# Depthwise stage: one fp32 matmul for each tap block, in place of three products of fp16 halves

## The chip, the cores and the metric

The kernel runs on one core of one Trainium2 chip. The metric is the device time of one execution in microseconds (us); lower is better.

## What is computed

Four layers follow each other on an array of 4 x 128 x 128 positions and 128 channels. Only the first one is touched here. Its part that matters:

```python
x = x + conv(_gn(x), A_kernel, B_kernel, gate_A_kernel, gate_B_kernel, W_out, b_out, 8)
...
gate_B = jax.nn.sigmoid(ifft_real(gB_f[None] * x_f))
b_spatial = ifft_real(B_f[None] * x_f)
b_t = b_spatial * gate_B
```

So each channel of the group-normalised image is convolved, circularly, with two 7 x 7 kernels of its own (a gate and a value kernel); the sigmoid of the one multiplies the other, and a logarithm of sigmoids follows. Each group of four channels is normalised over one image.

## The kernel before

`stage_depthwise` computes this for 128 channels in 32 *quads* of four channels (a quad is one normalisation group, `QUADS`, `GROUP`). The image of one channel and batch lies as 8 x 8 patches: the 64 positions of a patch and two neighbouring patch rows fill the 128 partitions, and 512 columns (4 batches x 8 x 16 patches) are the moving operand. The convolution becomes a product with a 128 x 64 block of taps (`vt`, read from DRAM already laid out). Output rows of even patches come from the tile `xe`, those of odd patches from `xo`, in which the two halves of the partitions are exchanged (turned): `xo[0:64]` is copied from `xe[64:128]` by a DMA of SP (`turned`, L482), `xo[64:128]` from `xe[0:64]`, one patch row further, by two VectorE copies (`shifted`, L735). The product with `xe` writes partitions 0 to 63 of a PSUM bank and that with `xo` partitions 64 to 127; the two stand next to each other in TensorE's program.

The products are made of fp16 halves. Normalised rows and taps are scaled by 64 and split in a high and a low fp16 part, and three products (high x high, high x low, low x high) are summed. For one quad the steps are:

- GpSimd normalises the four batches into `xn` (`norm`, L529, four instructions at L538).
- ScalarE rounds `xn` to the high half (`high`, L596, two instructions) and the taps to theirs (`high_taps`, L601); GpSimd subtracts for the low half (`split`, L526, two instructions); VectorE makes the taps' low half (`low_taps`, L730).
- SP and VectorE turn the high half and, later, the low half into `xo`.
- TensorE (`channel`, L561) makes 24 matmuls for a channel: 2 kernels x 2 column shifts `dc` x 3 products x 2 halves `xe`, `xo`.
- ScalarE takes the sigmoid of the gate (`gate`, L618), VectorE multiplies it with the value (`value`, L751); ScalarE's `tail` (L626) and `logs` (L635, with a table load each way) and VectorE's `softplus` (L760) follow one quad later, and ScalarE stores (`store`).

The order on each engine is written out by hand and semaphores join the engines. `xe`, `xo`, the halves of the taps `v` and `vt` have two slots, `xn` has one, PSUM has four banks for gates and four for values, so channel c waits for `value(c - 4)` (`bt_done`). VectorE also gathers the statistics of quads ahead (`stat`, L683) and, four times in the loop (before quads 2, 8, 16 and 24: `coefs_in`, at q = 0, 6, 14 and 22), turns them into coefficients with a small averaging matmul that stands before the fourth channel of the quad (`average`, L555). In the last seven quads it adds `near` (L775).

Of the kernel before, what the change touches and what calls it, by code (L numbers as in the profile page):

```python
# [8 lines left out]
F16 = mybir.dt.float16  # L9
# [6 lines left out]
P = 128  # L16
# [151 lines left out]
def stage_mix(nc, x_mix, hf, w_out, b_out, raw, gsum, ka, coef0, x1, stats1):  # L168
# [5 lines left out]
    with n.stack:  # L174
# [43 lines left out]
        with nc.Block() as block:  # L218
# [80 lines left out]
            def _(dve):  # L299
# [37 lines left out]
                link(nc.vector.tensor_scalar(v[:, 5, 0, 0, 0:B], co[:, :, 1], gsum[:, :], 1.0 / SA, ALU.mult, ALU.mult))  # L337
                link(nc.vector.tensor_scalar(v[:, 5, 0, 1, 0:B], co[:, :, 0], 1.0 / SA, None, ALU.mult))
# [68 lines left out]
def stage_depthwise(nc, x_quads, x_near, taps, kga, coef0, hf, raw, gsum):  # L407
# [4 lines left out]
    with n.stack:  # L412
        xq = n.sb("xq", [P, RING, B, GROUP, SR, SKP])
        xn = n.sb("xn", [P, GROUP, B, SR, SKP])
        xe = n.sb("xe", [P, 2, 2, GROUP, B, SR, SKP], F16)
        xo = n.sb("xo", [P, 2, 2, GROUP, B, SR, SKP], F16)
        vt = n.sb("vt", [P, 2, GROUP * KEYS])
        v = n.sb("v", [P, 2, 2, GROUP, 2, 2, PATCH], F16)
# [20 lines left out]
        (xn_done, hi_done, lo_done, o_ready, v_high, v_ready, gate_done, val_done,  # L439
# [3 lines left out]
                "xn_done", "hi_done", "lo_done", "o_ready", "v_high", "v_ready", "gate_done", "val_done", "sig_done",  # L443
# [16 lines left out]
        def flat(tile, s, hl, half):  # L460
            return tile[:, s, hl, 2 * half:2 * half + 2, :, :, :].rearrange("p c b r k -> p (c b r k)")

        def fresh(half):
            return xn[:, 2 * half:2 * half + 2, :, :, :].rearrange("p c b r k -> p (c b r k)")

        with nc.Block() as block:
            @block.sync
            def _(sp):
# [4 lines left out]
                def load_v(q):  # L473
                    sp.dma_start(vt[:, q % 2, :], taps[q, :, :]).then_inc(v_in[q % 2], 16)
# [7 lines left out]
                def turned(q, hl):  # L482

                    sp.wait_ge(hi_done if hl == 0 else lo_done, 2 * q + 2)
                    sp.dma_start(xo[0:HALF, q % 2, hl, :, :, :, :].rearrange("p c b r k -> p (c b r k)"),
                                 xe[HALF:P, q % 2, hl, :, :, :, :].rearrange("p c b r k -> p (c b r k)")
                                 ).then_inc(a_in[q % 2], 16)
# [12 lines left out]
                turned(0, 0)  # L500
                turned(0, 1)
                for q in range(STARTS[2], RING):
                    load_x(q)
                for q in range(QUADS):
                    if q < LAST:
                        turned(q + 1, 0)
                    if q + 2 < QUADS:
                        sp.wait_ge(v_ready, q + 1)
                        sp.wait_ge(v_high, q + 1)
                        load_v(q + 2)  # L510
                    if q < LAST:
                        turned(q + 1, 1)
                    if q + RING < QUADS:
                        sp.wait_ge(xn_done, B * (q + 1))
                        load_x(q + RING)
                    if q in coefs_in:
                        store_coef(coefs_in[q])
                sp.wait_ge(coef_stored, 16 * GROUPS)

            @block.gpsimd  # L520
            def _(pool):
                def split(q):

                    for half in range(2):
                        pool.wait_ge(hi_done, 2 * q + half + 1)
                        nc.gpsimd.tensor_tensor(flat(xe, q % 2, 1, half), fresh(half), flat(xe, q % 2, 0, half),  # L526
                                                ALU.subtract).then_inc(lo_done, 1)

                def norm(q):  # L529
# [12 lines left out]

                norm(0)
                split(0)
                norm(1)
                for q in range(QUADS):
                    if q < LAST:
                        split(q + 1)
                    if q + 2 < QUADS:
                        norm(q + 2)  # L550

            @block.tensor
            def _(pe):
# [7 lines left out]
                def channel(c):  # L561
# [27 lines left out]
            def _(act):  # L589
                def high(q, half):  # L590

                    if half == 0:
                        if q >= 2:
                            act.wait_ge(val_done, GROUP * (q - 1))
                        act.wait_ge(xn_done, B * (q + 1))
# [1422 lines left out]
```

## Time and profile before

| | |
|---|---|
| median of 3 runs | 2808.64 us (2806.25 to 2810.03) |
| the profiled execution | 2800.7 us |
| its span, first to last instruction | 2799.0 us |
| first to last matmul of the depthwise products | 32.9 to 506.1 us |
| mean granted TensorE clock, whole span | 0.935 of full speed |

The four stages run one after the other, with all engines meeting between them. So the change acts on the first 520 us; what follows is the same program, shifted.

### The profile page before, as it was taken

How to read it: one execution, taken by the hardware profiler on the slowest of the kernel's cores; microseconds unless marked ns; L12 is line 12 of the kernel's file. 1: busy time of each engine (PE TensorE's matmuls, PEld its weight loads, DVE VectorE, ACT ScalarE, POOL GpSimd, SP SyncE). 2: the span in 40 equal slices, each digit the busy share in tenths (PEclk: the TensorE clock that was granted, in tenths of full speed). 3: DMA queues.
4: the chain of work that ended last, by engine and by line, in shares of the span. 5: the costliest groups of instructions: out<-in, count | busy, mean ns of one | idle time of the engine just before them, and what ended most of it. 6: DMA issues, size and time to landing. Idle time of an engine off the chain costs nothing. (4 is left out here: it accounts for less than half of the span.)

```text
span 2799.0 us, 52066 instructions
## 1 busy us (share of the span) xinstructions
PE 2337.4 (84%) x17300; PEld 1698.6 (61%) x17300; DVE 2007.0 (72%) x3748; ACT 1763.4 (63%) x3213; POOL 1113.0 (40%) x1020
## 2 busy tenths in 40 slices
PE   4887877678736667675499999999998899999999
PEld 2444433233314445453388888888887688888887
DVE  7978878566641778887567777767776777777777
ACT  4888877556549767673377777777776333333333
POOL 4586765000014324244433333333331344444444
PEclk9999999899978888896699999999999899999999
DMA  8787745699953557574533333333331332332331
GB/s 293 228 244 221 237 129 143 231 381 384 373 165 102 196 180 260 180 265 145 174 136 135 119 120 121 135 135 135 135 135 74 135 116 102 112 116 103 112 115 56
DMA packets 286229, 481.25 MB, mean 172 GB/s; under 512 B 16435, under 2 KB 150083, under 8 KB 273859
## 3 DMA queue, kind: packets, MB, share of 16 engines
q1 hardware_dynamic: 152626, 412.72, 41.9%
q10 hardware_dynamic: 133520, 67.51, 8.3%
q8 instruction: 43, 0.70, 0.1%
q14 instruction: 40, 0.32, 0.0%
HBM read 292.34 MB, written 168.95 MB: 165 GB/s over the span
## 5 line engine op out<-in xcount | busy, mean ns | idle before, releaser
L1568 PE MATMUL lstm_z<-lstm_hs,lstm_wr 128*128 128x256 f32 x2048 | 484.6, 379 | 0.0
L1568 PEld LDWEIGHTS lstm_z<-lstm_hs,lstm_wr 128*128 128x128 f32 x2048 | 369.4, 190 | 42.5
L1723 POOL TENSOR_TENSOR lstm_xl<-lstm_xn,lstm_xh 128x512 f16<-128x512 f32 x128 | 176.4, 1379 | 452.0 <-ACT lstm_xh L1620 452.0
L1610 ACT ACTIVATE lstm_z<-lstm_z,lstm_bias 128x256 f32<-128x256 f32 x768 | 320.3, 443 | 24.1 <-PE lstm_z L1568 7.2
L1657 DVE TENSOR_TENSOR lstm_prod<-lstm_z,lstm_cell_gate 128x512 f32<-128x512 f32 x256 | 177.0, 691 | 213.5 <-ACT lstm_cell_gate L1610 213.5
L569 PE MATMUL dw_gate<-dw_xe,dw_v 128*64 128x512 f16 x768 | 210.6, 413 | 107.6 <-DVE dw_xo L742 45.7
L1562 PE MATMUL lstm_z<-lstm_xh,lstm_wh 128*128 128x256 f16 x1024 | 279.7, 273 | 13.2 <-POOL lstm_xl L1723 13.2
L1562 PE MATMUL lstm_z<-lstm_xl,lstm_wh 128*128 128x256 f16 x1024 | 279.7, 273 | 0.0
L1562 PE MATMUL lstm_z<-lstm_xh,lstm_wl 128*128 128x256 f16 x1024 | 279.7, 273 | 0.0
L1073 POOL TENSOR_TENSOR tri_xl<-tri_xn,tri_xh 128x512 f32 x128 | 158.7, 1240 | 271.4 <-ACT tri_xn L1215 271.2
L1883 ACT ACTIVATE rc_pair_hi<-rc_pair 128x256 f16<-128x256 f32 x128 | 53.3, 417 | 250.2 <-POOL rc_pair L1946 250.2
L569 PE MATMUL dw_gate<-dw_xo,dw_v 128*64 128x512 f16 x768 | 210.9, 413 | 0.0
L569 PEld LDWEIGHTS dw_gate<-dw_xe,dw_v 128*64 128x64 f16 x768 | 83.7, 114 | 208.3 <-DVE dw_xo L742 61.0
L569 PE MATMUL dw_val<-dw_xe,dw_v 128*64 128x512 f16 x768 | 207.4, 408 | 0.0
L569 PE MATMUL dw_val<-dw_xo,dw_v 128*64 128x512 f16 x768 | 207.3, 408 | 0.0
L526 POOL TENSOR_TENSOR dw_xe<-dw_xn,dw_xe 128x1152 f16<-128x1152 f32 x64 | 166.8, 2627 | 96.9 <-ACT dw_xe L596 96.9
L1636 ACT ACTIVATE lstm_tanh_c<-lstm_cell_gate 128x256 f32<-128x256 f32 x256 | 106.7, 417 | 135.8 <-DVE lstm_cell_gate L1663 128.4
L538 POOL TENSOR_SCALAR dw_xn<-dw_xq,dw_coef 128x576 f32<-128x576 f32 x128 | 161.1, 1271 | 60.5 <-DVEq L725 55.0
L1943 POOL TENSOR_TENSOR rc_even_lo<-rc_new,rc_even_hi 128x256 f16<-128x256 f32 x128 | 86.8, 678 | 204.1 <-ACT rc_even_hi L1881 204.1
L1845 PE MATMUL rc_conv_even<-rc_even_hi,rc_wh 128*128 128x256 f16 x640 | 150.6, 277 | 7.5 <-PEq L1788 7.0
L1846 PE MATMUL rc_conv_even<-rc_even_hi,rc_wl 128*128 128x256 f16 x640 | 149.2, 275 | 0.0
L1845 PE MATMUL rc_conv_pair<-rc_pair_hi,rc_wh 128*128 128x256 f16 x640 | 148.4, 274 | 0.0
(287 smaller groups left out, 6822.2 us busy)
## 6 DMA issues: line engine op xcount, KB each, us to landing
dw_xq<-in_x_quads_dram SPq DMA_DIRECT2D x32, 1152.0 KB, 7.8
hf<-dw_bt ACTq DMA_DIRECT2D x64, 512.0 KB, 3.9
mix_hin<-hf SPq DMA_DIRECT2D x64, 512.0 KB, 5.8
mix_xin<-in_x_mix_dram SPq DMA_DIRECT2D x64, 512.0 KB, 6.9
tri_xin<-x SPq DMA_DIRECT2D x64, 512.0 KB, 3.5
tri_xr<-x SPq DMA_DIRECT2D x64, 512.0 KB, 4.3
x<-tri_xo SPq DMA_DIRECT2D x64, 512.0 KB, 3.2
lstm_xin<-x SPq DMA_DIRECT2D x32, 1024.0 KB, 8.8
```

What stands on the lines that cost most here:

```text
L526: nc.gpsimd.tensor_tensor(flat(xe, q % 2, 1, half), fresh(half), flat(xe, q % 2, 0, half), ALU.subtract).then_inc(lo_done, 1)
L538: nc.gpsimd.tensor_scalar(xn[:, :, b, :, :].rearrange("p c r k -> p c (r k)"), xq[:, q % RING, b, :, :, :].rearrange("p c r k -> p c (r k) ...
L569: last = nc.tensor.matmul(ps[u][half, :], v[:, s, wt, u, dc, kern, :], tile[:, s, hl, u, :, :, dc:dc + SK].rearrange("p b r k -> p (b r) k ...
L1073: nc.gpsimd.tensor_tensor(plane_tile(xl, j, tt), halves_of(xn[:, tt, :]), plane_tile(xh, j, tt), ALU.subtract).then_inc(lo_done, 1)
L1562: nc.tensor.matmul(z[q][r % 2][:, g * N:(g + 1) * N], a[:, w, :], b, start=(g % 2 == 0 and p == 0), stop=False, skip_group_check=True)
L1568: return nc.tensor.matmul(z[q][r % 2][:, g * N:(g + 1) * N], wr[:, GATE_W[g], :], hs[:, q, :], start=False, stop=True, skip_group_check=True)
L1610: return nc.scalar.activation(out, z[q][s][:, g * N:(g + 1) * N], fn, bias=bc[:, GATE_W[g]:GATE_W[g] + 1], scale=DESCALE)
L1636: nc.scalar.activation(tc[:, q, :], cg[:, q, 0, :], ACT.Tanh).then_inc(tc_ready[q], 1)
L1657: nc.vector.tensor_tensor(prod[:, q, :, :].rearrange("c a n -> c (a n)"), z[q][s][:, 0:2 * N], cg[:, q, :, :].rearrange("c a n -> c (a n)" ...
L1723: nc.gpsimd.tensor_tensor(xl[:, k, b, :], xn[:, b, :], xh[:, k, b, :], ALU.subtract).then_inc(xl_done, 1)
L1845: nc.tensor.matmul(ps, wh[:, w, :], hi[:, :, i:i + cols], start=(i == 0), stop=False)
L1846: nc.tensor.matmul(ps, wl[:, w, :], hi[:, :, i:i + cols], start=False, stop=False)
```

## The change

Normalised rows and taps stay fp32. GpSimd writes the normalised rows straight into `xe`; `xn`, the halves and their instructions go. A channel has 8 matmuls of fp32 operands in place of 24 of fp16. Each quad is turned once, in fp32. The factors of 64 go. A taps slot is free only when its quad's matmuls are done, and so is a slot of `xe` for `norm`.

```diff
-        xn = n.sb("xn", [P, GROUP, B, SR, SKP])
-        xe = n.sb("xe", [P, 2, 2, GROUP, B, SR, SKP], F16)
-        xo = n.sb("xo", [P, 2, 2, GROUP, B, SR, SKP], F16)
-        vt = n.sb("vt", [P, 2, GROUP * KEYS])
-        v = n.sb("v", [P, 2, 2, GROUP, 2, 2, PATCH], F16)
+        xe = n.sb("xe", [P, 2, GROUP, B, SR, SKP])
+        xo = n.sb("xo", [P, 2, GROUP, B, SR, SKP])
+        vt = n.sb("vt", [P, 2, GROUP, 2, 2, PATCH])
...
                     if q < LAST:
-                        turned(q + 1, 0)
-                    if q + 2 < QUADS:
-                        sp.wait_ge(v_ready, q + 1)
-                        sp.wait_ge(v_high, q + 1)
-                        load_v(q + 2)
-                    if q < LAST:
-                        turned(q + 1, 1)
+                        turned(q + 1)
                     if q + RING < QUADS:
                         sp.wait_ge(xn_done, B * (q + 1))
                         load_x(q + RING)
                     if q in coefs_in:
                         store_coef(coefs_in[q])
+                    if q + 2 < QUADS:
+                        sp.wait_ge(val_done, GROUP * (q + 1))
+                        load_v(q + 2)
...
-                    if q >= 1:
-                        pool.wait_ge(hi_done, 2 * q)
-                        pool.wait_ge(lo_done, 2 * q)
+                    if q >= 2:
+                        pool.wait_ge(val_done, GROUP * (q - 1))
                     for b in range(B):
                         k = (q - STARTS[g]) * B + b
-                        nc.gpsimd.tensor_scalar(xn[:, :, b, :, :].rearrange("p c r k -> p c (r k)"),
+                        nc.gpsimd.tensor_scalar(xe[:, q % 2, :, b, :, :].rearrange("p c r k -> p c (r k)"),
...
                         for dc in range(2):
-                            for p, (wt, hl) in enumerate(((0, 0), (0, 1), (1, 0))):
-                                for half, tile in ((slice(0, HALF), xe), (slice(HALF, P), xo)):
-                                    last = nc.tensor.matmul(
-                                        ps[u][half, :], v[:, s, wt, u, dc, kern, :],
-                                        tile[:, s, hl, u, :, :, dc:dc + SK].rearrange("p b r k -> p (b r) k"),
-                                        start=(dc == 0 and p == 0), stop=(dc == 1 and p == 2))
+                            for half, tile in ((slice(0, HALF), xe), (slice(HALF, P), xo)):
+                                last = nc.tensor.matmul(
+                                    ps[u][half, :], vt[:, s, u, dc, kern, :],
+                                    tile[:, s, u, :, :, dc:dc + SK].rearrange("p b r k -> p (b r) k"),
+                                    start=(dc == 0), stop=(dc == 1))
...
-                    pe.wait_ge(o_ready, 4 * q + 4)
-                    pe.wait_ge(a_in[q % 2], 32 * (q // 2 + 1))
-                    pe.wait_ge(v_ready, q + 1)
+                    pe.wait_ge(xn_done, B * (q + 1))
+                    pe.wait_ge(o_ready, 2 * q + 2)
+                    pe.wait_ge(a_in[q % 2], 16 * (q // 2 + 1))
+                    pe.wait_ge(v_in[q % 2], 16 * (q // 2 + 1))
```

`split`, `high`, `high_taps` and `low_taps` and their calls are removed, and VectorE's `shifted(q + 1)` is called once, late in the turn of quad q, in place of `shifted(q + 1, 0)` in the early part and `shifted(q + 1, 1)` in the late part.

On SP's queue one quad's turn in the loop, before (`dw_xo<-dw_xe` is the turning, `dw_vt` the taps, `dw_xq` the rows; 64x2304 of fp16):

```order
L485 DMA dw_xo<-dw_xe 64x2304 [waits dw_hi_done]
L474 DMA dw_vt<-in_taps_dram 128x1024 [waits dw_v_high,dw_v_ready]
L485 DMA dw_xo<-dw_xe 64x2304 [waits dw_lo_done]
L470 DMA dw_xq<-in_x_quads_dram 128x2304 [waits dw_xn_done]
L478 DMA coef<-dw_coef 1x48 [waits dw_coef_ready]
```

and now, 64x2304 of fp32, the loop's first turn and the head of its second:

```order
L477 DMA dw_xo<-dw_xe 64x2304 [waits dw_xn_done]
L462 DMA dw_xq<-in_x_quads_dram 128x2304 [waits dw_xn_done]
L470 DMA coef<-dw_coef 1x48 [waits dw_coef_ready]
L466 DMA dw_vt<-in_taps_dram 128x1024 [waits dw_val_done]
L477 DMA dw_xo<-dw_xe 64x2304 [waits dw_xn_done]
```

Two turning DMAs of 288 KB have become one of 576 KB behind the normalisation alone, and the taps' load has moved behind the rows and waits for a whole quad of matmuls.

On GpSimd's queue the first quads, before (L538 normalises, L526 makes the low half):

```order
L538 TENSOR_SCALAR dw_xn<-dw_xq,dw_coef 128x4x144 [waits dw_coef_ready]
L538 TENSOR_SCALAR dw_xn<-dw_xq,dw_coef 128x4x144 x3
L526 TENSOR_TENSOR dw_xe<-dw_xn,dw_xe 128x1152 [waits dw_hi_done] x2
L538 TENSOR_SCALAR dw_xn<-dw_xq,dw_coef 128x4x144 [waits dw_lo_done,dw_hi_done,dw_coef_ready]
L538 TENSOR_SCALAR dw_xn<-dw_xq,dw_coef 128x4x144 x3
```

and now:

```order
L518 TENSOR_SCALAR dw_xe<-dw_xq,dw_coef 128x4x144 [waits dw_coef_ready]
L518 TENSOR_SCALAR dw_xe<-dw_xq,dw_coef 128x4x144 x3
L518 TENSOR_SCALAR dw_xe<-dw_xq,dw_coef 128x4x144 [waits dw_coef_ready]
L518 TENSOR_SCALAR dw_xe<-dw_xq,dw_coef 128x4x144 x3
L518 TENSOR_SCALAR dw_xe<-dw_xq,dw_coef 128x4x144 [waits dw_val_done,dw_coef_ready]
```

The subtractions are gone, and from the third quad on a normalisation waits for the matmuls of the quad two before (`val_done`), where it waited for ScalarE and for itself.

## Rows read from the trace of the kernel before

**Rows 1.** Windows: the stretch of the depthwise matmuls (length, busy by engine, PEclk, DMA)

```profile
33.00:505.00 472.00, 383.84 (x3073) 188.23 (x3074) 386.64 (x568) 373.51 (x381) 313.62 (x182) 0.95 0.67 198
```

**Rows 2.** Groups of instructions, TensorE: count, busy us, mean ns, idle before and releasers

```profile
L569 PE MATMUL dw_gate<-dw_xe,dw_v 128*64 128x512 f16 x768 | 210.6, 413 | 107.6 <-DVE dw_xo L742 45.7 <-DMA dw_xo<-dw_xe 30.0 <-DVE dw_bt L751 21.1
```

**Rows 3.** Waits, 0 to 510 us: who waited for whom, us, times, longest

```profile
POOL dw_xe L526 <- ACT dw_xe L596: 96.9, 33, 6.3
```

**Rows 4.** Timeline, TensorE, one channel's start: start us, us, instruction [idle before]

```profile
205.47 0.38 PE L569 MATMUL dw_gate<-dw_xe,dw_v 128*64 128x512 f16 x1 [0.59 <-issue]
...
205.69 0.38 PE L569 MATMUL dw_gate<-dw_xe,dw_v 128*64 128x512 f16 x1
205.71 0.38 PE L569 MATMUL dw_gate<-dw_xo,dw_v 128*64 128x512 f16 x1
...
206.36 0.41 PE L569 MATMUL dw_gate<-dw_xe,dw_v 128*64 128x512 f16 x1
...
206.60 0.41 PE L569 MATMUL dw_gate<-dw_xe,dw_v 128*64 128x512 f16 x1
```

**Rows 5.** Timeline, a matmul and the next weight load of the same half

```profile
201.00 0.38 PE L569 MATMUL dw_val<-dw_xe,dw_v 128*64 128x512 f16 x1
201.00 0.11 PEld L569 LDWEIGHTS dw_val<-dw_xe,dw_v 128*64 128x64 f16 x1
```

**Rows 6.** Timeline, TensorE, next stage: fp16 and fp32 matmuls of 512 columns

```profile
650.54 0.38 PE L390 MATMUL mix_acc<-mix_hh,mix_wl 128*128 128x512 f16 x1
650.75 1.02 PE L387 MATMUL mix_acc<-mix_xin,mix_ident 128*128 128x512 f32 x2
651.61 0.38 PE L390 MATMUL mix_acc<-mix_hh,mix_wh 128*128 128x512 f16 x1
```

**Rows 7.** Groups: weight loads of those fp32 matmuls

```profile
L387 PEld LDWEIGHTS mix_acc<-mix_xin,mix_ident 128*128 128x128 f32 x256 | 50.7, 199 | 22.2 <-issue 3.9 <-DMA mix_xin<-in_x_mix_dram 0.4 <-ACT mix_xo L262 0.2
```

**Rows 8.** Groups, 0 to 510 us: GpSimd and VectorE around the halves

```profile
L526 POOL TENSOR_TENSOR dw_xe<-dw_xn,dw_xe 128x1152 f16<-128x1152 f32 x64 | 166.8, 2627 | 96.9 <-ACT dw_xe L596 96.9
L538 POOL TENSOR_SCALAR dw_xn<-dw_xq,dw_coef 128x576 f32<-128x576 f32 x128 | 161.1, 1271 | 60.5 <-DVEq L725 55.0 <-POOL dw_xe L526 5.5
...
L760 DVE TENSOR_TENSOR dw_bt<-dw_e,dw_bt 128x1024 f32<-128x1024 f32 x62 | 102.2, 1689 | 1.3 <-ACT dw_e L635 0.5
...
L751 DVE SCALAR_TENSOR_TENSOR dw_bt<-dw_val,dw_bt 128x512 f32<-128x512 f32 x128 | 82.1, 680 | 70.6 <-ACT dw_bt L618 70.0 <-DVE dw_mg L723 0.2
L683 DVE BATCH_NORM_STATS2 dw_bs<-dw_xq 128x6 f32<-128x512 f32 x128 | 78.5, 675 | 5.6 <-DMA dw_xq<-in_x_quads_dram 5.4
...
L739 DVE COPY dw_xo<-dw_xe 64x2016 f16<-64x2016 f16 x64 | 55.9, 873 | 2.6 <-ACT dw_xe L596 0.6
```

**Rows 9.** Timeline, GpSimd: the slowest and the fastest four normalisations of a quad

```profile
200.52 7.25 POOL L538 TENSOR_SCALAR dw_xn<-dw_xq,dw_coef 128x576 f32<-128x576 f32 x4 [0.20 <-POOL dw_xe L526]
...
226.76 3.23 POOL L538 TENSOR_SCALAR dw_xn<-dw_xq,dw_coef 128x576 f32<-128x576 f32 x4 [0.20 <-POOL dw_xe L526]
```

**Rows 10.** The turning DMAs of 288 KB, line L485

```profile
DMA to landing us min/median/max: 3.0/4.4/10.8
```

**Rows 11.** Timeline, TensorE: the first depthwise matmul, and after two averages

```profile
32.89 0.61 PE L569 MATMUL dw_gate<-dw_xe,dw_v 128*64 128x512 f16 x1 [19.62 <-DMA dw_xo<-dw_xe]
...
45.31 0.40 PE L569 MATMUL dw_gate<-dw_xe,dw_v 128*64 128x512 f16 x1 [0.92 <-DVE dw_t L137]
...
130.99 0.64 PE L569 MATMUL dw_gate<-dw_xe,dw_v 128*64 128x512 f16 x1 [1.86 <-DVE dw_t L137]
...
131.42 0.63 PE L569 MATMUL dw_gate<-dw_xe,dw_v 128*64 128x512 f16 x1
```

**Rows 12.** Windows, TensorE: clock behind the second of these averages

```profile
132.00:134.00 2.00, 2.00 (x14) 0.50 0.57 235
```

**Rows 13.** Tile dw_val: ns min/median/max, first and last start in us

```profile
L569 PE MATMUL dw_val<-dw_xo,dw_v x768: 379/406/634, 35.5 to 505.7; 128*64 128x512 f16 x192
```

**Rows 14.** Timeline, VectorE: its products of the last three channels

```profile
507.22 1.88 DVE L751 SCALAR_TENSOR_TENSOR dw_bt<-dw_val,dw_bt 128x512 f32<-128x512 f32 x3
```

More of the change, by code:

```diff
@@ L336, in _ @@
                 dve.wait_ge(in_k, 16 * (1 + GROUP))
-                link(nc.vector.tensor_scalar(v[:, 5, 0, 0, 0:B], co[:, :, 1], gsum[:, :], 1.0 / SA, ALU.mult, ALU.mult))
-                link(nc.vector.tensor_scalar(v[:, 5, 0, 1, 0:B], co[:, :, 0], 1.0 / SA, None, ALU.mult))
+                link(nc.vector.tensor_scalar(v[:, 5, 0, 0, 0:B], co[:, :, 1], gsum[:, :], 1.0, ALU.mult, ALU.mult))
+                link(nc.vector.tensor_scalar(v[:, 5, 0, 1, 0:B], co[:, :, 0], 1.0, None, ALU.mult))
                 for b in range(B):
@@ L458, in stage_depthwise @@
                 stats_in[at + period].append(STARTS[g] + j)
[L460 to L464, printed above, removed]
         with nc.Block() as block:
@@ L473, in load_v @@
                 def load_v(q):
-                    sp.dma_start(vt[:, q % 2, :], taps[q, :, :]).then_inc(v_in[q % 2], 16)
+                    sp.dma_start(vt[:, q % 2, :, :, :, :].rearrange("p u d n m -> p (u d n m)"), taps[q, :, :]).then_inc(v_in[q % 2], 16)
                 def store_coef(g):
@@ L480, in store_coef, with turned @@
                                  ).then_inc(coef_stored, 16)
[L482 to L486, printed above, removed]
+                def turned(q):
+                    sp.wait_ge(xn_done, B * (q + 1))
+                    sp.dma_start(xo[0:HALF, q % 2, :, :, :, :].rearrange("p c b r k -> p (c b r k)"),
+                                 xe[HALF:P, q % 2, :, :, :, :].rearrange("p c b r k -> p (c b r k)")
                                  ).then_inc(a_in[q % 2], 16)
@@ L499, in _ @@
                 store_coef(0)
-                turned(0, 0)
-                turned(0, 1)
+                turned(0)
                 for q in range(STARTS[2], RING):
@@ L521, in _ @@
             def _(pool):
[L522 to L527, printed above, removed]
                 def norm(q):
@@ L541, in norm @@
                                                 ).then_inc(xn_done, 1)
-                norm(0)
-                split(0)
-                norm(1)
                 for q in range(QUADS):
[L547 to L550, printed above, removed]
+                    norm(q)
             @block.tensor
@@ L589, in _ @@
             def _(act):
[L590 to L595, printed above, removed]
-                    nc.scalar.activation(flat(xe, q % 2, 0, half), fresh(half), ACT.Copy).then_inc(hi_done, 1)
-                def high_taps(q):
-                    act.wait_ge(v_in[q % 2], 16 * (q // 2 + 1))
-                    nc.scalar.activation(v[:, q % 2, 0, :, :, :, :].rearrange("p c d n m -> p (c d n m)"),
-                                         vt[:, q % 2, :], ACT.Copy, scale=SW).then_inc(v_high, 1)
                 def store(q, half):
@@ L640, in root @@
                                          ).then_inc(root_ready, 1)
-                high_taps(0)
                 root(0)
-                high(0, 0)
-                high(0, 1)
                 for q in range(QUADS):
-                    if q < LAST:
-                        high(q + 1, 0)
                     if q >= 2:
                         store(q - 2, 0)
-                    if q < LAST:
-                        high(q + 1, 1)
-                    if q >= 2:
                         store(q - 2, 1)
-                    if q < LAST:
-                        high_taps(q + 1)
                     if q >= 1:
@@ L725, in coefficients, with shifted @@
                     dve.sem_inc(coef_ready, 1)
[L727 to L735 removed]
+                def shifted(q):
                     s = q % 2
[L738 removed]
+                    dve.wait_ge(xn_done, B * (q + 1))
                     nc.vector.tensor_copy(
[L740 to L741 removed]
+                        xo[HALF:P, s, :, :, 0:SR - 1, :].rearrange("p c b r k -> p (c b) (r k)"),
+                        xe[0:HALF, s, :, :, 1:SR, :].rearrange("p c b r k -> p (c b) (r k)")).then_inc(o_ready, 1)
                     nc.vector.tensor_copy(
[L743 to L744 removed]
+                        xo[HALF:P, s, :, :, SR - 1, :].rearrange("p c b k -> p (c b) k"),
+                        xe[0:HALF, s, :, :, 0, :].rearrange("p c b k -> p (c b) k")).then_inc(o_ready, 1)
                 def value(c):
@@ L782, in _ @@
                 coefficients(0)
-                low_taps(0)
                 stat(2)
                 stat(3)
-                shifted(0, 0)
+                shifted(0)
                 stat(4)
-                shifted(0, 1)
                 for q in range(5, STARTS[2]):
@@ L809, in late @@
                         if q < LAST:
-                            low_taps(q + 1)
-                            shifted(q + 1, 1)
+                            shifted(q + 1)
                     if q in coefs_in:
```

24 lines of the change are left out of this document (5 added, 19 removed).

## The prediction

> **What bounds the kernel now.** The stages run one after the other, so I read only the first, in this order: the windows, to see whether one engine is full; the groups of TensorE, to see what ends its idle time; the waits and the timeline, to see the pace while it works. In the 472 us from 33 to 505 us no engine is full: TensorE 383.8 us busy, VectorE 386.6, ScalarE 373.5, GpSimd 313.6, at a clock of 0.95 [rows 1]. TensorE's idle time ends mostly when a turned tile is ready, by VectorE's copy (45.7 us) or by the DMA (30.0, of which 19.6 at the start), and then with a PSUM bank coming free (21.1) [rows 2, 11]. The tile is late because each quad passes through GpSimd, ScalarE, GpSimd again, then VectorE and SP: GpSimd alone waits 96.9 us for the high half [rows 3]. So it is a chain through four engines with TensorE near behind. The stretch lasts from 32.9 to 505.7 plus the last 0.4, 506.1 us [rows 11, 13]: 473.2 us, or 3.70 us a channel.
>
> While TensorE works, `xe` and `xo` run side by side: they start 0.00 to 0.03 us apart, and the next pair follows after 0.21 to 0.22 us for the first column shift and 0.24 for the second [rows 4]. A channel of 12 pairs then takes 6 x 0.216 + 6 x 0.242 = 2.75 us, 352 us for all 128. The rest of the 473 is waiting, and time at half clock after waits.
>
> **What the change does to TensorE.** The nearest row for an fp32 matmul with 512 columns is the identity product of the next stage. It is recorded twice (x2), and the next matmul starts 0.86 us behind it, where an fp16 one takes 0.21 [rows 6]: 0.43 us a record, four times fp16 in all. A channel has 4 pairs in place of 12, so 4 x 0.86 = 3.44 us if the halves still run side by side, 128 x 3.44 = 440 us against 352: TensorE gets 25% more work. That is the price; the gain is that nearly all of its waiting goes.
>
> Do they run side by side? No row has an fp32 matmul on half of the columns. The bounds are 440 us (all of it overlapped) and 881 (none). Two observations put it near 440. An fp32 record takes 0.43 us for 512 words of 4 bytes a partition, an fp16 one 0.216 for 256 words, the same words per us; and the fp16 pair's second shift, which starts in the middle of a word and touches 9 words where the first touches 8, costs 0.242 against 0.216, so the pairs already run at this word rate, in both halves at once [rows 4, 6]. The fp32 pair asks for no more, and its second shift starts at a whole word. The other thing is order: `xe`'s two records come first, then `xo`'s two. A matmul starts behind the one ahead of it, so `xo`'s first waits until `xe`'s second starts and runs beside it, and `xo`'s second runs beside the next pair's first. After one step of skew each step still holds two records. If every step also lost the 0.03 us that the halves are apart, 1024 steps would lose 31 us; as they also start 0.00 apart, I take none and keep 31 for the range.
>
> Weight loads hide: an fp16 load of 64 columns takes 0.11 us and starts with the matmul ahead of it in its own half [rows 5], and the fp32 loads of the next stage (0.2 us) lie within 0.43 us steps [rows 6, 7].
>
> The Trainium skill, "TensorE: Matmul & The Clock Gate", section Part 3 on packing small matmuls, says that weight loads overlap running matmuls only where their row groups differ. Here both halves use all 128 rows, so by that rule every record would also pay its load, and the sum would be some 150 us longer; this case's trace disagrees for fp16, with a load of 0.11 us inside a 0.22 us step.
>
> **What it does to the others.** GpSimd loses the subtractions (166.8 us), and its 128 normalisations stay (161.1) [rows 8]: 5.0 us a quad. ScalarE loses three roundings a quad, VectorE the taps' low half and one of two rounds of copies. VectorE keeps per quad 4 x 0.68 + 2 x 1.69 + 4 x 0.68 = 8.8 us and one fp32 round of copies; no row has that, so it lies between the 0.87 of the fp16 copy and 3.4, twice what an instruction of two fp32 operands takes for half as many elements: I take 1.5, nearer to the copy, 10.3 us in all [rows 8]. A quad of TensorE takes 4 x 3.44 = 13.8 us. So no other engine is the bound.
>
> New is where the normalisation stands: its slot comes free when the quad two before is done, so normalising, turning and copying must fit beside one quad of matmuls. The normalisation takes 3.23 to 7.25 us [rows 9], the turning DMA, for half the bytes, 3.0 to 10.8, median 4.4 [rows 10]; twice that at worst, and I take 6. 5.0 + 6 = 11 < 13.8: hidden, with 2.8 us to spare. The taps' load is issued a whole quad ahead of its use.
>
> **The sum**, against the profiled execution (2800.7 us). First matmul: 32.9, unchanged, since the turning DMA stands behind the same row loads. Body: 440. Half clock: behind 0.92 us of idleness at 45 us a matmul took 0.40, behind 1.86 us at 131 us it took 0.64, pairs stood 0.43 apart and the granted clock was 0.50, 1.2 GHz [rows 11, 12]; three such us lose 1.5, so 1.5 at the start and 3 behind four averages (0 to 6). The averages: about 0.5 for the matmul, 0.95 idle, and 0.9 for VectorE's products coming late behind them, 4 x 2.4 = 9.5. Small waits in a first run of a new order: 4 (0 to 10). Last matmul at 32.9 + 440 + 4.5 + 9.5 + 4 = 491, against 506.1: -15. At the end VectorE's last products stood until 509.1, 3.0 behind the last matmul, as they queued behind ScalarE's table loads and `near` [rows 14]; with 13.8 us a quad only the last one is left, 0.7: -2. Sum -17, so 2784 for that execution. The runs' median stands 7.9 higher, at 2808.6, and I forecast against it: 2791.
>
> **Rivals.** (a) *The halves do not overlap*: something in a two-record matmul keeps the other half waiting. Then 881 us of body, 441 more: -17 + 441, about 3233. For it: no row shows such a pair. Against: word rate and order, above. It decides early: the change breaks even at 440 + 17 = 457 us, 0.446 a step, so an overlap that loses a mere 0.017 us a step is enough to lose the gain. (b) *Each step loses the 0.03 us*: -17 + 31 = +14, 2823; half of it gives no change. (c) *The new chain is the bound*: 7.25 + 8.8 (twice the median DMA) = 16.05 us a quad, 2.3 over 13.8, 32 x 2.3 = 74: +57 at worst, 2866; with 6 for the DMA, 13.25, nothing. For it: normalisation and VectorE get into each other's way in the slow rows. Against: VectorE has less to do when it runs. (d) *Weight loads come out*: 1024 x 0.11 to 0.2 = 113 to 205 us, at the middle +142, 2951. For it: fp32 loads on half of the columns are not in the trace. Against: rows 5 to 7, in which loads hide.
>
> **How the numbers follow.** The forecast has 0.62, (a) 0.13, (b) 0.14, (c) 0.08, (d) 0.03. The forecast's own range: without small waits, clock losses and late products -17 - 4 - 4.5 - 3 = -28, 2780; with 6 more of waits and 3 more of clock 2800. The range takes in (b) and the milder half of (c): 2780 to 2828. Outside lie (a), (d) and the worse half of (c), 0.13 + 0.03 + 0.03 = 0.19. A measurement of this kernel tells 0.2%, 5.6 us, from no change. Faster: the forecast 0.62, with 0.02 of (b) and (c), where they cost little: 0.64. Same: 0.04 of (b), 0.04 of (c): 0.08. Slower: the rest, 0.28.
>
> **What would show it.** Right: 2048 records of 0.43 us steps, `xo`'s first starting with `xe`'s second; TensorE busy for some 445 us of 458 with a clock near 1; idle time only at the averages. Wrong: records of one half starting only when the other's have ended (a); steps of 0.46 (b); idle time each quad that ends with the turning DMA or VectorE's copy (c); load records between matmuls (d).

## The result, and the profile after

The changed kernel takes 2772.51 us (median of 4 runs, 2765.01 to 2776.19) against 2809.14 us for the kernel before, a ratio of 0.9868 with a 95% interval of 0.9846 to 0.989: 36.6 us faster, where 17 were forecast, and below the range's low end of 2780. The profiled execution took 2765.01 us (span 2763.3, mean granted clock 0.944). Two repeats below put the gain at 26.5 and 24.2 us.

Windows over the stretch of [rows 1], same columns:

```profile
33.00:505.00 472.00, 447.03 (x2063) 149.11 (x2064) 302.45 (x488) 294.66 (x304) 102.78 (x122) 0.98 0.71 208
```

TensorE is busy 447 us of it (384 before) and has finished by 480.5; VectorE and ScalarE have lost 84 and 79 us, GpSimd two thirds of its work. One engine is full now.

The groups that answer to [rows 2] and [rows 8]:

```profile
L542 PE MATMUL dw_gate<-dw_xe,dw_vt 128*64 128x512 f32 x512 | 242.5, 596 | 23.7 <-DMA dw_xo<-dw_xe 20.0
...
L518 POOL TENSOR_SCALAR dw_xe<-dw_xq,dw_coef 128x576 f32<-128x576 f32 x128 | 109.8, 874 | 346.3 <-PE dw_val L542 330.9
```

Of the 107.6 us of idle time ahead of TensorE's gate matmuls 23.7 are left, 20.0 of them the start, which every variant has. GpSimd now waits for TensorE (330.9 us), where it waited for ScalarE [rows 3]: the direction of the waiting has turned round. A normalisation takes 0.87 us in the mean against 1.27 [rows 8].

The timeline of TensorE at the pace that holds in nearly the whole stretch (answers to [rows 4]):

```profile
199.75 0.59 PE L542 MATMUL dw_gate<-dw_xe,dw_vt 128*64 128x512 f32 x1
199.75 0.59 PE L542 MATMUL dw_gate<-dw_xo,dw_vt 128*64 128x512 f32 x1
200.18 0.59 PE L542 MATMUL dw_gate<-dw_xe,dw_vt 128*64 128x512 f32 x1
200.18 0.59 PE L542 MATMUL dw_gate<-dw_xo,dw_vt 128*64 128x512 f32 x1
```

Both halves start together, a step takes 0.43 us, and there are 1024 steps: the halves overlap entirely. The same view at the start and at the second average (answers to [rows 11]):

```profile
33.21 1.08 PE L542 MATMUL dw_gate<-dw_xe,dw_vt 128*64 128x512 f32 x1 [19.96 <-DMA dw_xo<-dw_xe]
...
34.09 1.06 PE L542 MATMUL dw_gate<-dw_xe,dw_vt 128*64 128x512 f32 x1
...
129.21 0.43 PE L531 MATMUL dw_gate<-dw_mom,dw_ones 128*128 128x64 f32 x2
130.60 0.64 PE L542 MATMUL dw_gate<-dw_xe,dw_vt 128*64 128x512 f32 x1 [0.95 <-DVE dw_t L137]
...
131.08 0.59 PE L542 MATMUL dw_gate<-dw_xe,dw_vt 128*64 128x512 f32 x1
...
131.51 0.59 PE L542 MATMUL dw_gate<-dw_xe,dw_vt 128*64 128x512 f32 x1
```

At the start four steps take 0.85 us, twice the later 0.43: half clock by their pace, though the windows show a granted clock of 1.00 from 33 to 35 us. Behind the average TensorE has been idle for 0.95 us; the first step is 0.48 and the next 0.43, and the granted clock from 130.6 to 132.6 us is 1.00: no half clock, where [rows 11, 12] had it behind 1.86 us of idleness.

The end of the stretch (tile dw_val, as [rows 13]):

```profile
L542 PE MATMUL dw_val<-dw_xe,dw_vt x512: 592/592/592, 36.6 to 480.1; 128*64 128x512 f32 x171
...
L693 DVE SCALAR_TENSOR_TENSOR dw_bt<-dw_val,dw_bt x128: 678/691/692, 38.6 to 480.8; 128x512 f32<-128x512 f32 x128
```

The last step starts at 480.1 and takes 0.43: last matmul at 480.5 against 506.1. VectorE's last product ends 1.0 us behind it, before 3.0 [rows 14].

**Where the 35.7 us between the two spans came from.** The first and last fp16 products of the next stage, mix, and one matmul per group of the stage behind it, triangle, mark the stages. Tile mix_acc, after:

```profile
L390 PE MATMUL mix_acc<-mix_hh,mix_wh x128: 379/379/634, 504.1 to 760.6; 128*128 128x512 f16 x128
```

| profile | mix's first such product | mix, first to last | triangle, first to last | span |
|---|---|---|---|---|
| before | 532.0 | 260.5 | 416.4 | 2799.0 |
| after | 504.1 | 256.5 | 412.5 | 2763.3 |
| before, repeated | 532.9 | 262.1 | 420.1 | 2804.3 |
| after, repeated | 505.4 | 264.0 | 417.2 | 2776.1 |
| after, repeated again | 506.1 | 258.7 | 420.0 | 2773.3 |

The stage that was changed gives 27.9 us. Another 8 came in mix and triangle, whose code is the same; experiment 4 asks whether they belong to the change.

### The profile page after: what moved, and what is told of

Read it like the earlier page. It is cut to its first block and busy times, and to the rows that moved or that the text cites. A ratio compares the mean times of both kernels' runs of the same rounds, so it can differ in the third digit from the quotient of the medians.

```text
span 2763.3 us, 49668 instructions
## 1 busy us (share of the span) xinstructions
PE 2393.1 (87%) x16276; PEld 1655.2 (60%) x16276; DVE 1906.2 (69%) x3652; ACT 1666.6 (60%) x3116; POOL 897.9 (32%) x956
## 5 line engine op out<-in xcount | busy, mean ns | idle before, releaser
L542 PE MATMUL dw_gate<-dw_xe,dw_vt 128*64 128x512 f32 x512 | 242.5, 596 | 23.7 <-DMA dw_xo<-dw_xe 20.0
L542 PE MATMUL dw_gate<-dw_xo,dw_vt 128*64 128x512 f32 x512 | 242.5, 596 | 0.0
L542 PE MATMUL dw_val<-dw_xe,dw_vt 128*64 128x512 f32 x512 | 240.6, 592 | 0.0
L542 PE MATMUL dw_val<-dw_xo,dw_vt 128*64 128x512 f32 x512 | 240.6, 592 | 0.0
L518 POOL TENSOR_SCALAR dw_xe<-dw_xq,dw_coef 128x576 f32<-128x576 f32 x128 | 109.8, 874 | 346.3 <-PE dw_val L542 330.9
L542 PEld LDWEIGHTS dw_gate<-dw_xe,dw_vt 128*64 128x64 f32 x512 | 69.5, 137 | 168.7 <-issue 160.3
L693 DVE SCALAR_TENSOR_TENSOR dw_bt<-dw_val,dw_bt 128x512 f32<-128x512 f32 x128 | 86.1, 688 | 120.7 <-PE dw_val L542 104.6
L542 PEld LDWEIGHTS dw_val<-dw_xe,dw_vt 128*64 128x64 f32 x512 | 69.7, 136 | 147.1 <-issue 147.1
```

Of the source, the lines that this page charges most:

```text
L518: nc.gpsimd.tensor_scalar(xe[:, q % 2, :, b, :, :].rearrange("p c r k -> p c (r k)"), xq[:, q % RING, b, :, :, :].rearrange("p c r k -> p ...
L542: last = nc.tensor.matmul(ps[u][half, :], vt[:, s, u, dc, kern, :], tile[:, s, u, :, :, dc:dc + SK].rearrange("p b r k -> p (b r) k"), sta ...
```

## Experiments

Seven questions, twelve runs, three of them repeats of the two kernels; each ratio is to the kernel before, run on the same chip (medians there 2804.4 to 2805.2 us). "Lost" is what TensorE's steps in the depthwise stretch took beyond their median, added over all steps longer than 1.1 medians (counted from the starts of the records of `xe`): 118.6 us of 473.2 before, 7.8 us of 447.3 after.

**1. fp32 matmuls alone.** The work and order of before, matmuls in fp32; the low halves are made into tiles that nobody reads, and each of the two turning DMAs moves two channels in fp32.

```diff
-                            for p, (wt, hl) in enumerate(((0, 0), (0, 1), (1, 0))):
-                                for half, tile in ((slice(0, HALF), xe), (slice(HALF, P), xo)):
...
+                            for half, tile in ((slice(0, HALF), xe), (slice(HALF, P), xo)):
+                                last = nc.tensor.matmul(
+                                    ps[u][half, :], v[:, s, u, dc, kern, :],
```

> One part of the change alone: 8 fp32 matmuls a channel, but the old chain stays (ScalarE's copy and GpSimd's subtraction of each quad, the taps' two passes, turning in two pieces). The low halves that it makes are read by nobody. Theory (the shorter chain gave the gain, and the longer matmuls alone don't hide the old one): VectorE needs 12 us a quad and some 15.5 in the last seven, the chain stalls TensorE as before; within 10 us of the kernel before, 2798 to 2812. Rival (a quad of 13.8 us of matmuls hides the old chain too): like the changed kernel but for the last seven quads, 2772 to 2790, with TensorE's idle time gone from the first 24 quads.

Measured: 2811.68 us, ratio 1.0027 (1.0005 to 1.0049). The steps are 0.43 us as in the changed kernel, but 41.8 us are lost. TensorE's waits, 33 to 512 us:

```profile
PE dw_gate L570 <- DVE dw_xo L743: 15.2, 9, 4.3
PE dw_gate L570 <- DVE dw_bt L752: 8.9, 5, 1.8
```

So the arithmetic alone brings nothing: it makes TensorE's part 88 us longer and takes 77 us of losses away, and the last matmul ends at 514.6 against 506.1 before. The time is the one expected, but the chain does not stall TensorE as before: by the starts of its matmuls 11 of the first 24 quads go at TensorE's own pace (13.7 to 13.9 us), where the rival had all of them, and the losses sit in the others. The gain needs the other engines' work removed too.

**2. The short chain alone.** The changed kernel with its rows and taps as single fp16 values, three matmuls on the same data in place of three products.

```diff
-        xe = n.sb("xe", [P, 2, GROUP, B, SR, SKP])
-        xo = n.sb("xo", [P, 2, GROUP, B, SR, SKP])
+        xe = n.sb("xe", [P, 2, GROUP, B, SR, SKP], F16)
+        xo = n.sb("xo", [P, 2, GROUP, B, SR, SKP], F16)
...
+                            for p in range(3):
```

> The other part alone: the short chain of the changed kernel, with 24 fp16 matmuls a channel on rows normalised straight to fp16 (ScalarE still rounds the taps). The low halves are left out: all three products read the high ones. Theory (TensorE's own work is now the only bound): 352 us of matmuls and 8 of waits in place of 440 and 8, 88 us less than the changed kernel, about 2685. Rival (the next bound stands close behind, normalising and turning a quad beside 11 us of matmuls, or VectorE in the last seven quads): 20 to 50 us of idle time come back, 2705 to 2735, with idle time that ends with the turning DMA, VectorE's copy or a PSUM bank.

Measured: 2693.46 us, ratio 0.9612 (0.9584 to 0.964). Tile dw_val, then the window of the stretch:

```profile
L545 PE MATMUL dw_val<-dw_xe,dw_vh x768: 379/406/631, 35.1 to 395.2; 128*64 128x512 f16 x192
```

```profile
33.00:396.00 363.00, 356.73 (x3080) 175.70 (x3076) 270.21 (x460) 309.08 (x321) 106.99 (x120) 1.00 0.75 231
```

TensorE's fp16 work fits into 363 us with 10.6 lost. Between this and the changed kernel lie 85 us, which is what fp32 costs on TensorE (440 against 352); the 110 us between this and the kernel before are what the work on the halves, and the waiting it brings, cost beside TensorE.

**3. Does the order of the halves matter?** The loop over the halves stands outside that over the column shifts.

```diff
-                        for dc in range(2):
-                            for half, tile in ((slice(0, HALF), xe), (slice(HALF, P), xo)):
+                        for half, tile in ((slice(0, HALF), xe), (slice(HALF, P), xo)):
+                            for dc in range(2):
```

> The changed kernel with another order of the same 8 matmuls: for each kernel both column shifts on xe, then both on xo, so four records of one half stand in line ahead of the other's. Theory (each half of the columns runs its own line of matmuls, and TensorE looks past a matmul that waits for its half): steps of 0.43 us with both halves busy, the same time within 6 us, 2766 to 2779. Rival (matmuls start strictly in line and the halves overlap only because their records stood one apart): part of each channel runs on one half alone, from 1 step of 8 (55 us) up to all of them (440 us) more, 2825 to 3210.

Measured: 2779.94 us, ratio 0.9923 (0.9898 to 0.9949); steps of 0.43 us, last product at 482.3, 9.4 us lost. TensorE's timeline:

```profile
199.69 0.59 PE L542 MATMUL dw_val<-dw_xe,dw_vt 128*64 128x512 f32 x1
199.75 0.59 PE L542 MATMUL dw_val<-dw_xo,dw_vt 128*64 128x512 f32 x1
200.12 0.59 PE L542 MATMUL dw_val<-dw_xe,dw_vt 128*64 128x512 f32 x1
```

`xo` follows `xe` by 0.06 us in place of 0.01, and the step stays 0.43. So the rival is out: `xo`'s first matmul runs beside `xe`'s first, ahead of `xe`'s second that stands before it in the program. The time lies 1 us above the expected range, and the stage ends like the changed kernel's (mix's first product at 506.4). The order doesn't matter here, and a distance between the halves is not added to the step.

**4. Is the 8 us in later stages the change's?** Both kernels were repeated, and the changed one was given 14 ScalarE copies at the end of the stage so that all that follows starts later.

```diff
+                for k in range(14):
+                    nc.scalar.activation(idle[:, :], e[:, :, :].rearrange("p u m -> p (u m)"), ACT.Copy).then_inc(idled, 1)
+                    act.wait_ge(idled, k + 1)
```

> The kernel before once more, unchanged, for a second profile of its later stages: the stages behind the depthwise one were 9 us shorter in the changed kernel's profile (mixing 4, triangle 6, the rest 1 longer), though their program is the same. If that is the spread from execution to execution, this profile has its mixing and triangle stages off by several us from the first one's 277 and 536; if it belongs to the change, they repeat within 2 us.

> The changed kernel once more, unaltered, beside the kernel before. Open is what the 8 to 9 us are that the first comparison showed beyond the 27.7 us by which the depthwise stage ended earlier. Theory, they are spread between chips and executions in stages that the change doesn't touch: the gain here is that of the stage alone, 25 to 31 us, a ratio of 0.989 to 0.991, and mix and triangle in the profile take 277 to 280 and 534 to 539 us. Rival, they belong to the change: again 35 to 38 us, a ratio near 0.987, with mix near 273 and triangle near 529 us.

> The changed kernel, unaltered, on the same chip as the mixed version with three slots, to compare these two directly and to see whether the gain is the stage's alone for a second time: 25 to 31 us under the kernel before, a ratio of 0.989 to 0.991, if the 8 to 9 us more of the first comparison were spread; near 0.987 if they come with some chips or executions.

> The changed kernel with 14 chained ScalarE copies of 128x2048 words at the end of the depthwise stage, some 2 us each, so that all later stages start about 28 us later, near where they start in the kernel before; nothing else differs. Theory that later stages don't care when they start: the changed kernel's time plus 27 to 29 us. Rival that their start time matters and the change gained 8 us that way: plus 35 to 37 us.

Measured: the kernel before against itself 1.0007 (0.999 to 1.0023). The changed kernel 2778.73 us, ratio 0.9905 (0.9889 to 0.9921), 26.5 us; a second time 2780.22 us, ratio 0.9918 (0.9902 to 0.9934), 24.2 us, a little under what was expected. The stage itself repeats within about 1 us (table above: 27.9, then 27.5 and 26.8 against the repeated kernel before), while mix takes from 256.5 to 264.0 us in three profiles of one kernel. In the kernel before, repeated, mix came out within 2 us and triangle 3.7 us longer, which decides little by itself. All fourteen profiles together, the two kernels' and the experiments', do: with the same code, mix takes 256.5 to 266.2 us and triangle 412.5 to 424.6, and the first profile of the changed kernel is the lowest of all in both. It was also the fastest of that kernel's four runs, and the kernel before stood at 2809.14 there, some 4 us above its medians in the later comparisons. Delayed: 2801.95 us, ratio 0.9988 (0.9975 to 1.0002), 23.2 us over the changed kernel on that chip; mix's first product stands at 529.7 in place of 505.4, 24.3 us later: of the copies' 26.7 us (14 x 1.909) some lie in the pause between the stages. The cost is about that delay: under the 27 to 29 us expected, and 12 us less than the rival asked. So the later stages don't care when they start, and the 8 us of the first comparison are spread in stages that the change does not touch. Why they came out short there was not found.

**5. Was it the length of the chain?** The kernel before, its halves and all, with the chain two quads ahead of TensorE (and so the averages one quad earlier, and one slot fewer in the ring of rows).

```diff
-        xe = n.sb("xe", [P, 2, 2, GROUP, B, SR, SKP], F16)
-        xo = n.sb("xo", [P, 2, 2, GROUP, B, SR, SKP], F16)
+        xe = n.sb("xe", [P, 3, 2, GROUP, B, SR, SKP], F16)
+        xo = n.sb("xo", [P, 3, 2, GROUP, B, SR, SKP], F16)
...
-                    if q < LAST:
-                        split(q + 1)
                     if q + 2 < QUADS:
-                        norm(q + 2)
+                        split(q + 2)
+                    if q + 3 < QUADS:
+                        norm(q + 3)
...
-                    if q < LAST:
-                        high(q + 1, 0)
+                    if q + 2 < QUADS:
+                        high(q + 2, 0)
```

> The kernel before with its fp16 halves and all its work, in which high halves, low halves, turning and copies run two quads ahead of TensorE instead of one: three slots for xe and xo in place of two (one slot fewer in the ring of rows), the averages one quad earlier. Theory that the kernel before lost its time to the length of the chain in one quad, not to the amount of work of any engine: steps over the usual pace sum to 30 to 70 us in place of 119, TensorE's last matmul at 420 to 460 us in place of 506, and the whole 45 to 85 us under the kernel before, so under the changed kernel too (2720 to 2765). Rival that the four engines' work and their contention set the pace: the last matmul within 15 us of 506, the whole within 15 us of the kernel before.

Measured: 2811.68 us, ratio 1.0022 (1.0008 to 1.0036), 124.6 us lost, last matmul at 513.9. The theory fell, and the rival held. GpSimd's timeline, two quads:

```profile
165.48 4.72 POOL L530 TENSOR_TENSOR dw_xe<-dw_xn,dw_xe 128x1152 f16<-128x1152 f32 x2 [1.34 <-ACT dw_xe L602]
170.40 7.26 POOL L542 TENSOR_SCALAR dw_xn<-dw_xq,dw_coef 128x576 f32<-128x576 f32 x4 [0.20 <-POOL dw_xe L530]
```

1.34 of waiting, 4.72 of subtraction, 0.20, 7.26 of normalisation: 13.52 us, the quad's whole period. `xn` has one buffer, so a normalisation waits for the subtraction of the quad ahead, and that for ScalarE's rounding of what was normalised: a loop, which no lead over TensorE shortens. The kernel before has it too: behind the row of 7.25 in [rows 9], which starts at 200.52, come 1.34 of waiting and 4.72 of subtraction, and the next normalisation starts at 214.04, 13.52 later. Where VectorE has two rounds of statistics to gather (eight instructions of L692), a quad takes 15.4 us and GpSimd is not the one that is full: it waits 6.1 us for ScalarE there. VectorE's timeline, one such quad and the first row of the next:

```profile
205.11 4.54 DVE L769 TENSOR_TENSOR dw_bt<-dw_e,dw_bt 128x1024 f32<-128x1024 f32 x2
209.57 1.87 DVE L760 SCALAR_TENSOR_TENSOR dw_bt<-dw_val,dw_bt 128x512 f32<-128x512 f32 x3
211.37 2.46 DVE L692 BATCH_NORM_STATS2 dw_bs<-dw_xq 128x6 f32<-128x512 f32 x4
213.90 0.69 DVE L760 SCALAR_TENSOR_TENSOR dw_bt<-dw_val,dw_bt 128x512 f32<-128x512 f32 x1
214.62 1.24 DVE L748 COPY dw_xo<-dw_xe 64x2016 f16<-64x2016 f16 x1
215.79 0.21 DVE L751 COPY dw_xo<-dw_xe 64x288 f16<-64x288 f16 x1
216.03 2.47 DVE L692 BATCH_NORM_STATS2 dw_bs<-dw_xq 128x6 f32<-128x512 f32 x4
218.43 1.21 DVE L739 SCALAR_TENSOR_TENSOR dw_v<-dw_vt,dw_v 128x1024 f16<-128x1024 f32 x1
219.66 0.68 DVE L748 COPY dw_xo<-dw_xe 64x2016 f16<-64x2016 f16 x1
220.26 0.22 DVE L751 COPY dw_xo<-dw_xe 64x288 f16<-64x288 f16 x1
220.52 4.54 DVE L769 TENSOR_TENSOR dw_bt<-dw_e,dw_bt 128x1024 f32<-128x1024 f32 x2
```

From 205.11 to 220.52 no row has a pause: VectorE is full in this quad. TensorE's waits, 33 to 505 us:

```profile
PE dw_gate L575 <- DVE dw_bt L760: 45.0, 27, 2.9
PE dw_gate L575 <- DVE dw_v L739: 37.4, 22, 4.8
```

**6. GpSimd's loop opened.** The same with two buffers for `xn` (and `near`'s table in a ring slot that has come free, for room).

```diff
-        xn = n.sb("xn", [P, 1, GROUP, B, SR, SKP])
+        xn = n.sb("xn", [P, 2, GROUP, B, SR, SKP])
...
+                    if q + 3 < QUADS and q not in coefs_in:
+                        norm(q + 3)
                     if q + 2 < QUADS:
                         split(q + 2)
```

> The fp16 kernel that runs two quads ahead, with a second buffer for the normalised rows, so that GpSimd normalises the next quad while ScalarE rounds this one. Theory formed on the run before it: its pace is set by loops among the engines, by GpSimd's 13.5 us a quad (normalising 7.3, subtracting 4.7, 1.3 idle for ScalarE's rounding) where VectorE has no statistics to do, and by VectorE's full queue at 15.4 us where it has; so the 1.3 us can go in about half of the quads and no more: 5 to 25 us less than the version with one buffer, 2785 to 2806. Rival that GpSimd's loop alone sets the pace of all quads: 40 us or more less, under 2770. Rival that neither does: no difference within 5 us.

Measured: 2802.96 us, ratio 0.9987 (0.9974 to 0.9999), 8.7 us under the version with one buffer (on another chip). GpSimd's timeline shows the 1.34 us gone:

```profile
156.67 6.97 POOL L545 TENSOR_SCALAR dw_xn<-dw_xq,dw_coef 128x576 f32<-128x576 f32 x4 [0.20 <-POOL dw_xe L533]
163.61 4.73 POOL L533 TENSOR_TENSOR dw_xe<-dw_xn,dw_xe 128x1152 f16<-128x1152 f32 x2
168.54 7.08 POOL L545 TENSOR_SCALAR dw_xn<-dw_xq,dw_coef 128x576 f32<-128x576 f32 x4 [0.20 <-POOL dw_xe L533]
```

A quad there takes 11.9, but those with two rounds of statistics still 15.4. By the starts of TensorE's matmuls 12 of the 32 quads are shorter than with one buffer, by 20 us in all, and 6 are longer, by 8. So the loop is worth some 10 us, as the theory had it, and it alone does not set the pace.

**7. Both in part.** Some channels of a quad as fp32 matmuls, the others as fp16 halves (`WHOLE` is the number of fp32 channels), with rounding, subtraction and the taps' halves for the others alone; then, with one fp32 channel, a third slot for `bt`, with ScalarE's stores behind the first gate of a quad and the `near` products behind the work that TensorE waits for.

```diff
+                            if u < WHOLE:
...
+                            else:
+                                for p, (wt, hl) in enumerate(((0, 0), (0, 1), (1, 0))):
+                                    for half, tile in ((slice(0, HALF), he), (slice(HALF, P), ho)):
```

```diff
-        bt = n.sb("bt", [P, 2, GROUP, TILE])
+        bt = n.sb("bt", [P, 3, GROUP, TILE])
```

> The changed kernel with two channels of each quad as fp32 matmuls and the other two as three products of fp16 halves, whose high and low halves are made and turned for these two alone. TensorE then needs 2 x 3.44 + 2 x 2.75 = 12.4 us a quad in place of 13.7, 396 us in all, and GpSimd, ScalarE and VectorE get back half of the work that the change took from them. Theory that the change won by taking work out of the other engines' loops and pays with TensorE's fp32 time: both can be had in part, the last matmul at 437 to 452 us in place of 481, the whole 30 to 45 us under the changed kernel (2733 to 2750). Rival that half of the work already brings the loops' 13.5 to 15.4 us a quad back: the last matmul at 475 us or later, no gain over the changed kernel.

> The same with one fp32 channel and three of fp16 halves: TensorE needs 11.7 us a quad, 374 us, and the other engines get three quarters of the work back. Theory: GpSimd (normalising 3.2 to 7.3, subtracting 3.5 to 4.4) and VectorE's periods with statistics, not TensorE, are now the bound in most quads, at 12.5 to 14.5 us: the last matmul between 440 and 480 us, no better than with two and two by more than 10 us. Rival that TensorE remains the bound: the last matmul at 415 to 425 us, 20 us under two and two.

> One fp32 channel and three of fp16 halves, with one loop among the engines opened: a third slot for the outputs bt, ScalarE's stores issued behind the first gate of a quad instead of ahead of it (there ScalarE stood 35 us for VectorE's softplus, and VectorE 46 us for ScalarE's gates), and the near products put behind the work that TensorE waits for. Theory that waits among ScalarE and VectorE, not the sum of their work, lengthen the quads: 10 to 30 us less than with two slots, a ratio of 0.976 to 0.984 to the kernel before. Rival that VectorE's work itself (369 of 427 us busy) is the bound: within 6 us of the version with two slots, 0.985 to 0.989.

Measured: two and two 2778.5 us, ratio 0.9915 (0.9892 to 0.9939), last product at 476.2, no gain over the changed kernel: the theory missed by 28 us or more, and the rival held. One and three 2767.64 us, 0.987 (0.9853 to 0.9887), last product at 469.0, within the 440 to 480 expected; it is 11 us under two and two, a little more than the 10 that the theory allowed. With three slots 2774.26 us, 0.988 (0.9863 to 0.9897), last product at 478.8, no gain from the three edits together. On that last chip the changed kernel stood at 0.9918 (0.9902 to 0.9934), so the mixed version is some 6 us ahead of it: it beats both kernels, by little. Windows, one and three, up to the last product:

```profile
33.00:469.00 436.00, 393.17 (x2820) 170.10 (x2818) 375.04 (x629) 348.93 (x350) 241.39 (x151) 0.96 0.72 215
```

TensorE's waits with three slots show who is late:

```profile
PE dw_gate L587 <- DVE dw_bt L781: 43.8, 18, 6.4
```

VectorE is busy 375 of 436 us again, near its 387 of 472 before [rows 1], and TensorE waits for its products. Most of what TensorE saves comes back as lost time: beyond its own matmuls the stretch lasts 8 us in the changed kernel, 48 with two and two (443.6 against 396) and 64 with one and three (437.6 against 374). The losses are not even: by the starts of TensorE's matmuls 14 of the 32 quads of one and three go at TensorE's own 11.7 us, and 21 us are lost in the last seven, where `near` stands in VectorE's queue. No run tried to spread that work.

## Why the prediction was right, and where it was wrong

- **The body, right.** 440 us were forecast; 1024 steps with a median of 0.429 us make 439.7. Rival (a), no overlap, and (b), 0.03 us a step, are out; experiment 3 shows that even 0.06 us between the halves does not lengthen the step. One detail was wrong: `xo`'s first record was to start with `xe`'s second, but it starts with `xe`'s first, so a half does not wait for the other's second record, nor for its second matmul (experiment 3). "A matmul starts behind the one ahead of it" does not hold between the two halves.
- **Weight loads, right.** The fp32 loads take 136 ns (median) and hide in steps of 429; rival (d) is out, and with it what the Trainium skill ("TensorE: Matmul & The Clock Gate", Part 3) says, that loads overlap running matmuls only where the row groups differ: this trace disagrees for fp32 too.
- **The other engines, right.** Forecast for a quad: normalisation 5.0, turning 6, copies 1.5. The rows show 3.24 in most quads, a median of 4.8 from issue to landing, and 1.21 + 0.30. It hides in 13.7 us, and (c) is out.
- **The losses on TensorE, mis-sized: the step that failed in the changed stage.** The sum had half clock 4.5, averages 9.5 and small waits 4, together 18. The stretch shows 7.8: 1.7 at the start (1.5 forecast), 4 x 1.47 = 5.9 at the averages and 0.2 elsewhere. So the 3 us of half clock behind the averages, the 0.9 us of late products behind each, and the 4 of small waits did not come. The first two were read from rows of a kernel in which VectorE was behind [rows 11, 12], though the row at 45.31 already shows an average with 0.92 us of idleness and no half clock behind it; the 4 rested on no row. With VectorE free, TensorE's idle time at an average is the 0.95 of the coefficients and no more. That is 10.2 us of the miss: last matmul forecast at 491, measured 480.5.
- **The end, right**: 3.0 us behind the last matmul became 1.0, 2 gained.
- **The later stages, put at no change: the step that took the time out of the range.** -17 with 10.2 fewer losses is -27.2, and the stage shows -27.9, -27.5 and -26.8. The low end of -28 was the stage's best case and left nothing for the 2280 us behind it, "the same program, shifted". They are the same program, but two profiles of it differ by several us. Those gave 8 us more in the first comparison, and in the repeats they did not: by these the forecast's 2808.64 x 0.9905 and x 0.9918 are 2782.0 and 2785.6, inside the range by little.
- **What bounded the kernel before, half right.** "A chain through four engines with TensorE near behind" named the right waits [rows 2, 3] and not what sets the pace. Experiment 5 shows that it is not the distance between normalising and the matmul. The loop through GpSimd's one `xn` is a part: in the kernel before the normalisations of neighbouring quads start 13.5 us apart in 11 of 31 cases, and opening the loop gave some 10 us (experiment 6). That VectorE's full queue sets much of the rest is read from timelines, such as that of the quad of 15.4 us; no run took work from VectorE alone. The wrong picture did the forecast no harm, by luck: the change takes work from both (fast normalisations, no subtraction, half of the copies), while a change that only ran the chain earlier gained nothing.

## What to carry to other kernels

Before calling a chain the bound, look for the loop in it: add up one engine's work and its waits for its own earlier work over one period, and compare with the pace; a chain can be hidden by running further ahead, a loop or a full engine cannot. Idle time and clock losses that are read where the engine waits for late partners belong to those partners: when the change makes them early, price them anew instead of carrying them over. And give the range the spread of the stages that stay, even when the sum speaks of one stage alone.

## What was not expected of the hardware

Rows for the second point: GpSimd's subtraction beside VectorE's L769 of 220.52 (the kernel of experiment 5), then the changed kernel's two timelines, where L702 is the same work.

```profile
221.47 5.83 POOL L530 TENSOR_TENSOR dw_xe<-dw_xn,dw_xe 128x1152 f16<-128x1152 f32 x2 [6.14 <-ACT dw_xe L602]
```

```profile
203.10 3.24 POOL L518 TENSOR_SCALAR dw_xe<-dw_xq,dw_coef 128x576 f32<-128x576 f32 x4 [10.49 <-PE dw_val L542]
```

```profile
203.65 2.46 DVE L633 BATCH_NORM_STATS2 dw_bs<-dw_xq 128x6 f32<-128x512 f32 x4
...
211.03 2.36 DVE L702 TENSOR_TENSOR dw_bt<-dw_e,dw_bt 128x1024 f32<-128x1024 f32 x2
```

- fp32 matmuls on the two halves of the columns run in step, 0.01 us apart, or 0.06 with the other order, at 0.429 us a step for both.
- Some instructions of VectorE and GpSimd slow each other. VectorE's two products of L769 took 4.54 us with the subtraction at 221.47 beside them, and 2.36 in the changed kernel; that pair of subtractions took 5.83, and 4.72 in the quad of 165.48. Four normalisations took 7.26 us in the row of 170.40 and 3.24 in most of the changed kernel's quads; the copy of 214.62 took 1.24 with a normalisation beside it and that of 219.66 took 0.68 without. Not all slow each other: VectorE's products with a PSUM operand (0.69) and four of its statistics (2.46) took no longer beside a normalisation, and the one of 203.10, with a product and statistics beside it, took 3.24. The Trainium skill, "SBUF — State Buffer", section "SBUF: two separate sides", says that the two engines share a pair of ports, which one instruction holds until it ends, and that of VectorE's instructions those in a two-port mode or with two SBUF inputs take it. These rows agree: L769 reads two SBUF tiles, the products and statistics that kept their time read one. Which instruction held what was not tried.
- 0.95 us of idle time on TensorE was followed by one step of 0.48 and then full pace, four times.
